# Rotary embedding with its pairs 64 partitions apart, in the linear attention of a four-layer kernel

## The reference, cut to the layer that the change touches

The kernel computes four residual layers over 16 batches of 512 tokens of width 128. The first begins with a linear attention with 16 heads of width 8; q and k get a rotary embedding and the map elu(x) + 1.

## Time and profile before

| what | value |
|---|---|
| time, median of 3 | 1526.29 us (1525.73 to 1536.03) |
| the profiled execution, its time and span | 1526.64 us, 1524.8 us |
| PE / DVE / ACT / POOL busy | 85% / 66% / 53% / 45% |
| mean granted TensorE clock | 0.94 |
| L344, POOL product of 128x512 | mean 1271 ns, x64 |
| L751, DVE masking of 128x512 from PSUM | mean 676 ns, x192 |

### The profile page before, as it was taken

The page is one execution under the profiler, slowest core; times in us unless marked ns, Lnnn a source line. Parts: engine busy times, 40 slices in busy tenths (PEclk is TensorE's granted clock), DMA queues, the critical chain, the costliest instruction groups (busy, mean ns, idle before and its releaser), DMA issues. The chain is left out here.

```text
span 1524.8 us, 34022 instructions
## 1 busy us (share of the span) xinstructions
PE 1296.3 (85%) x10546; PEld 1013.7 (66%) x10546; DVE 1003.6 (66%) x3454; ACT 801.9 (53%) x1647; POOL 689.2 (45%) x845
## 2 busy tenths in 40 slices
PE   3899999999983999999999992667399999749996
PEld 1566666666652888888888881556277776539996
DVE  3677878787844788888888884456467777512221
ACT  2344444444423766666666660455266666525553
POOL 2344444444420044353444535223557788426665
PEclk9999999999975999999999996899699999969998
DMA  2231313131103000000000001556401112169881
GB/s 76 35 42 23 41 21 41 21 41 21 28 2 83 1 8 16 7 14 7 7 14 7 14 8 43 148 168 179 137 25 56 56 58 61 43 230 314 261 259 35
DMA packets 61579, 101.02 MB, mean 66 GB/s; under 512 B 9698, under 2 KB 36331, under 8 KB 61120
## 3 DMA queue, kind: packets, MB, share of 16 engines
q1 hardware_dynamic: 51648, 78.58, 20.1%
q0 software_dynamic: 9856, 21.52, 4.6%
HBM read 62.96 MB, written 29.75 MB: 61 GB/s over the span
## 5 line engine op out<-in xcount | busy, mean ns | idle before, releaser
L1138 DVE TENSOR_TENSOR m_Sl<-m_S,m_Sh 128x512 fp32r<-128x512 f32 x256 | 175.0, 693 | 32.5 <-ACT m_S L1050 27.6
L1050 ACT ACTIVATE m_S<-PS,W 128x512 f32<-128x512 f32 x256 | 175.3, 685 | 33.6 <-PE PS L958 30.5
L1413 POOL DMA_INDIRECT rows<-r_row,r_posi x128 | 139.7, 1091 | 37.4 <-issue 37.3
L1399 POOL TENSOR_TENSOR r_soft<-r_euler,r_soft 128x32 f32<-128x32 f32 x16 | 86.8, 5427 | 133.0 <-DVE r_soft L1295 133.0
L1045 ACT ACTIVATE m_Sh<-PS,W 128x512 fp32r<-128x512 f32 x128 | 88.1, 689 | 105.9 <-PE PS L958 105.6
L751 DVE TENSOR_TENSOR am<-PS,C 128x512 f32<-128x512 f32 x192 | 119.4, 676 | 20.5 <-PE PS L443 20.5
L956 PE MATMUL PS<-m_HH,m_w1h 128*128 128x512 f32 x256 | 110.8, 433 | 14.2 <-DVE m_HL L1102 14.0
L1631 PEld LDWEIGHTS PS<-f_wt,f_hid 128*128 128x128 f32 x960 | 119.6, 192 | 4.0
L1631 PE MATMUL PS<-f_wt,f_hid 128*128 128x128 f32 x960 | 120.0, 276 | 0.0
L1620 PE MATMUL PS<-f_xT,f_wt 128*128 128x256 f32 x480 | 119.6, 387 | 0.0
L344 POOL TENSOR_TENSOR am<-am,C 128x512 f32<-128x512 f32 x64 | 81.3, 1271 | 78.1 <-ACT am L624 78.1
(11 more groups left out here) (245 smaller groups left out, 3222.1 us busy)
## 6 DMA issues: line engine op xcount, KB each, us to landing
f_wt<-wr SPq DMA_DIRECT2D x40, 578.0 KB, 4.6
f_row<-rows SPq DMA_DIRECT2D x40, 260.0 KB, 2.9
f_wt<-wr SPq DMA_DIRECT2D x40, 256.0 KB, 2.9
f_row<-rows SPq DMA_DIRECT2D x40, 132.0 KB, 2.1
mid<-f_res SPq DMA_DIRECT2D x40, 128.0 KB, 2.7
rows<-r_padding SPq DMA_DIRECT2D x16, 260.0 KB, 3.3
X<-x SPq DMA_DIRECT2D x16, 256.0 KB, 5.4
qr<-qphi SPq DMA_DIRECT2D x64, 64.0 KB
```

Of the source, the lines that this page charges most:

```text
L1050: nc.scalar.activation(S[:, n % 3, :], PS[:, n % 3, :], ACT.Silu, bias=w("b1")[:, n:n + 1]).then_inc(s_ready, 1)
L1138: nc.vector.tensor_tensor(Sl[:, n % 4, :], S[:, n % 3, :], Sh[:, n % 4, :].bitcast(F32), ALU.subtract).then_inc(sl_ready, 1)
L1413: nc.gpsimd.indirect_dma_start(out=self.rows, out_offset=bass.IndirectOffsetOnAxis(ap=self.posi[:, u, t:t + 1], axis=0), in_=self.row[:, u ...
```

```diff
--- before.py
+++ after.py
@@ -56,7 +56,7 @@
 def _columns():
-    for name, n in [("pw", P), ("q", P), ("qs", P), ("k", P), ("ks", P), ("v", P), ("o", P), ("gate", P),
+    for name, n in [("pw", P), ("q", P), ("k", P), ("v", P), ("o", P), ("gate", P),
                     ("moe_gate", MOE), ("dw", 3), ("b_gate", 1), ("ln_g", 1), ("ln_b", 1),
                     ("b1", MOE * MOE_CHUNKS), ("b2", MOE), ("router0", EXPERTS),
                     ("q1", P), ("k1", P), ("v1", P), ("router1", EXPERTS), ("br1", EXPERTS),
@@ -245,7 +245,7 @@
         xn_ready = sem("xn_ready"); xnT_psum = sem("xnT_psum"); xnT_ready = sem("xnT_ready")
         taps_made = sem("taps_made"); pw_psum = sem("pw_psum"); x1_ready = sem("x1_ready")
         delta_ready = sem("delta_ready")
-        qk_psum = sem("qk_psum"); qk_read = sem("qk_read"); rot_step = sem("rot_step"); exp_ready = sem("exp_ready")
+        qk_psum = sem("qk_psum"); qk_read = sem("qk_read"); rot_summed = sem("rot_summed"); exp_ready = sem("exp_ready")
         phi_ready = sem("phi_ready"); v_psum = sem("v_psum"); v_ready = sem("v_ready")
         kT_psum = sem("kT_psum"); ktok_ready = sem("ktok_ready")
         q_stacked = sem("q_stacked"); k_stacked = sem("k_stacked")
@@ -263,7 +263,7 @@
         block = ctx.enter_context(nc.Block())
         ident = c("ident")
 
-        COPIES = 16 * 4
+        COPIES = 16 * 8
 
         def diagonal(t, u, tile):
 
@@ -308,7 +308,10 @@
                 for which, (src, dst, signal) in enumerate([(qphi, qr, q_stacked), (kphi, kr, k_stacked)]):
                     sp.wait_ge(phi_ready, 2 * b + which + 1)
                     for j in range(4):
-                        sp.dma_start(dst[32 * j:32 * j + HD, u, :, :], src[32 * j:32 * j + 32, u, :]).then_inc(signal, 16)
+                        for o in range(2):
+                            to = 32 * j + HD // 2 * o
+                            sp.dma_start(dst[to:to + HD // 2, u, :, :],
+                                         src[64 * o + 16 * j:64 * o + 16 * j + 16, u, :]).then_inc(signal, 16)
 
             def steps(b, u, n, f, c_):
                 if n is not None:
@@ -358,6 +361,10 @@
                 nc.gpsimd.tensor_tensor(delta[:, 1 - u, 1:], x1T[:, 1 - u, 1:], x1T[:, 1 - u, 0:SEQ - 1],
                                         ALU.subtract).then_inc(delta_ready, 1)
 
+            def sum_rotated(f, n):
+                pool.wait_ge(qk_read, 2 * f + n + 1)
+                nc.gpsimd.tensor_tensor(rot[:, n, 0, :], rot[:, n, 0, :], rot[:, n, 1, :], ALU.add).then_inc(rot_summed, 1)
+
             def weigh_keys(f, u):
                 pool.wait_ge(kp_ready, f + 1)
                 after_previous(pool, den_psum, f)
@@ -367,7 +374,9 @@
                 if n is not None:
                     inverse_deviation(n, ln1_stats, mv, ve, ve1_done, rstd, rstd1_ready, shift, shift1_ready, xn_ready, negated)
                 if f is not None:
+                    sum_rotated(f, 0)
                     differences(f, u, c_)
+                    sum_rotated(f, 1)
                 if b is not None:
                     mask_last(b, 0)
                     keep_x1(b, u)
@@ -403,12 +412,8 @@
                 pe.wait_ge(x1_ready, b + 1)
                 after_previous(pe, qk_read, b, 2)
                 if since(b, 2):
-                    pe.wait_ge(am_ready, 12 * (b + (-1)) - (1 - n))
-                    if n:
-                        pe.wait_ge(raw_ready, 4 * (b + (-1)))
-                nc.tensor.matmul(PS[:, 1 + 2 * n, :], w(name), x1T[:, u, :], start=True, stop=True)
-                nc.tensor.matmul(PS[:, 2 + 2 * n, :], w(name + "s"), x1T[:, u, :],
-                                 start=True, stop=True).then_inc(qk_psum, 1)
+                    pe.wait_ge(am_ready, 12 * (b + (-1)) - (2 - n))
+                nc.tensor.matmul(PS[:, 1 + n, :], w(name), x1T[:, u, :], start=True, stop=True).then_inc(qk_psum, 1)
 
             def values(b, u):
                 for t in range(CT):
@@ -612,8 +617,9 @@
                 ins.then_inc(v_ready, 1)
 
             def exps(b, n):
-                act.wait_ge(rot_step, 6 * b + 3 * n + 3)
-                nc.scalar.activation(ex[:, n, :], rot[:, n, 0, :], ACT.Exp, bias=minus_one[:, 0:1]).then_inc(exp_ready, 1)
+                act.wait_ge(rot_summed, 2 * b + n + 1)
+                nc.scalar.activation(ex[:, n, :], rot[:, n, 0, :], ACT.Exp)
+                nc.scalar.activation(rot[:, n, 1, :], rot[:, n, 0, :], ACT.Relu).then_inc(exp_ready, 1)
 
             def raw_scores(b, t):
                 act.wait_ge(scores_psum, 16 * b + 4 * t + 4)
@@ -662,9 +668,10 @@
                     gate_tanh(c_)
                 if f is not None:
                     exps(f, 0)
-                    exps(f, 1)
                 if b is not None:
                     raw_scores(b, 0)
+                if f is not None:
+                    exps(f, 1)
                 if n is not None:
                     normalise(n)
                 if f is not None:
@@ -708,20 +715,17 @@
 
                 after_previous(dve, phi_ready, b, 2)
                 dve.wait_ge(qk_psum, 2 * b + n + 1)
-                nc.vector.tensor_tensor(rot[:, n, 0, :], PS[:, 1 + 2 * n, :], c("cos"), ALU.mult).then_inc(rot_step, 1)
-                nc.vector.tensor_tensor(rot[:, n, 1, :], PS[:, 2 + 2 * n, :], c("sin"), ALU.mult).then_inc(qk_read, 1)
-
-            def rotated(b, n):
-                dve.wait_ge(rot_step, 6 * b + 3 * n + 1)
-                dve.wait_ge(qk_read, 2 * b + n + 1)
-                nc.vector.scalar_tensor_tensor(rot[:, n, 0, :], rot[:, n, 0, :], 1.0, rot[:, n, 1, :],
-                                               ALU.add, ALU.add).then_inc(rot_step, 2)
+                nc.vector.tensor_tensor(rot[:, n, 0, :], PS[:, 1 + n, :], c("cos"), ALU.mult)
+                for o in range(2):
+                    at, to = slice(64 * o, 64 * o + 64), slice(64 - 64 * o, 128 - 64 * o)
+                    ins = nc.vector.tensor_tensor(rot[to, n, 1, :], PS[at, 1 + n, :], c("sin")[at], ALU.mult)
+                ins.then_inc(qk_read, 1)
 
             def phi(b, u, n, dst):
                 dve.wait_ge(exp_ready, 2 * b + n + 1)
                 after_previous(dve, (q_stacked, k_stacked)[n], b, COPIES)
-                nc.vector.scalar_tensor_tensor(dst[:, u, :], ex[:, n, :], 1.0, rot[:, n, 0, :], ALU.min,
-                                               ALU.max).then_inc(phi_ready, 1)
+                nc.vector.scalar_tensor_tensor(dst[:, u, :], ex[:, n, :], 1.0, rot[:, n, 1, :], ALU.min,
+                                               ALU.add).then_inc(phi_ready, 1)
 
 
             def prefix(b, u):
@@ -795,17 +799,16 @@
                 if c_ is not None:
                     divide(c_)
                 if f is not None:
-                    rotated(f, 0)
                     rotate(f, 1)
-                    rotated(f, 1)
-                    phi(f, 1 - u, 0, qphi)
                 if b is not None:
                     mask_scores(b, 0)
                     mask_state(b, 0)
                 if f is not None:
-                    phi(f, 1 - u, 1, kphi)
+                    phi(f, 1 - u, 0, qphi)
                 if c_ is not None:
                     close(c_)
+                if f is not None:
+                    phi(f, 1 - u, 1, kphi)
                 if b is not None:
                     invert(b)
                     mask_scores(b, 1)
@@ -2079,7 +2082,7 @@
 def _stacked_rows():
 
     p = np.arange(P)
-    return 32 * (p % 4) + HD * (p // 32) + p % 32 // 4
+    return 32 * (p % 4) + HD * (p % 64 // 16) + 2 * (p % 16 // 4) + p // 64
 
 
 def _constants():
@@ -2091,7 +2094,7 @@
     inv_freq = (np.float32(1.0) / np.power(np.float32(10000.0), np.arange(0, HD, 2, dtype=np.float32) / np.float32(HD))).astype(np.float32)
     theta = np.arange(SEQ, dtype=np.float32)[None, :] * inv_freq[(nat % HD) // 2][:, None]
     t["cos"] = np.cos(theta)
-    t["sin"] = np.sin(theta) * np.where(nat % 2 == 0, -1.0, 1.0)[:, None]
+    t["sin"] = np.sin(theta) * np.where(nat % 2 == 0, 1.0, -1.0)[:, None]
     t["tri"] = p[:, None] <= p[None, :]
     t["before"] = p[:, None] < p[None, :]
     t["block"] = nat[:, None] // HD == p[None, :] // HD
@@ -2113,8 +2116,7 @@
     col = lambda a: a.reshape(-1, 1)
     rows = lambda a: np.broadcast_to(a, (P, a.shape[-1]))
     t = {
-        "pw": i["L0_attn_w_pw"].T, "q": qkv[:P][nat].T, "qs": qkv[:P][nat ^ 1].T, "k": qkv[P:2 * P][nat].T,
-        "ks": qkv[P:2 * P][nat ^ 1].T, "v": qkv[2 * P:].T, "o": i["L0_attn_w_o"].T, "gate": i["L0_attn_w_gate"].T,
+        "pw": i["L0_attn_w_pw"].T, "q": qkv[:P][nat].T, "k": qkv[P:2 * P][nat].T, "v": qkv[2 * P:].T, "o": i["L0_attn_w_o"].T, "gate": i["L0_attn_w_gate"].T,
         "moe_gate": i["L0_attn_w_moe_gate"].T, "dw": i["L0_attn_w_dw"], "b_gate": col(i["L0_attn_b_gate"]),
         "ln_g": col(i["L0_attn_ln_g"]), "ln_b": col(i["L0_attn_ln_b"]),
         "b1": i["L0_attn_b1"].reshape(MOE * MOE_CHUNKS, P).T, "b2": i["L0_attn_b2"].T,
```

## The result

The change made the kernel slower: 1538.89 us median (1533.74 to 1544.72) against 1526.75 us for the kernel before, a ratio of 1.0079 with a 95% interval of 1.0065 to 1.0093. The profiled execution has a span of 1534.5 us, 9.7 us more than before, and a mean granted clock of 0.926 against 0.94.

A forecast was written before the change was run, and what follows sets the result against it. No engine was taken as full; a TensorE-VectorE relay bounds the linear attention's 25.7 us step. 14 steps at 1.0 us give 14 us, the start-up 2 us: 1526.3 - 16 = 1510 us, range 1502 to 1521.

The forecast's parts named there:

- The step that failed: Linear attention's steady step: k projection, GpSimd sums, ScalarE's Relus and twice as many copies fall into gaps, costing nothing.
- nothing is gained there: From the division to the next scores: these wait for k products; a second half product of 0.68 us replaces q's sum.
- The relay between TensorE and VectorE: Steady step of 25.7 us, no engine full: gate logits start near 321.95, not 322.95, so the chain gains 1.0 us.
- the right length for a half: Rotary products on VectorE: a second half product was estimated at the same 0.68 us as the removed sum of q.
- The start-up: Before the steady steps, where the projections are bare: the change gives 2 us.
- The doubled copies: Stacking copies, twice as many: they fall into gaps and add no time.
- The feared contention: GpSimd's sums stretch three VectorE instructions on the path: 1.8 us a step against 1.0 gained; slower by over 1%: 0.07.
- this rival: The strongest way to a slower kernel, VectorE instructions stretched beside GpSimd's sums: 1539 us; slower by over 1% had 0.07.

## Why the prediction was wrong

The prediction was 1510 us, a gain of 16 us; the measured time is 1538.89 us against 1526.75, a loss of 12 us.

**The main cause.** Dropping the second projections left TensorE waiting 1.55 to 1.79 us before the first scores of each batch in the steady steps, where it had waited about 0.5 us. After that longer wait the granted clock fell from 1.00 to 0.50 (2.4 to 1.2 GHz) for some 3 to 4 us in 7 of 12 steps, and such a step took 26.53 us in place of 24.99. Putting one useless matmul of 1.0 us into the wait took the kernel from 1538.89 to 1523.05 us (ratio to the kernel before 1.0079 and 0.9989, a gain of 13.7 us), with the twelve steps at 24.95 us on average and the clock at 1.00. The Trainium skill, in "TensorE: Matmul & The Clock Gate", section "A second HAM failure mode: psum-queue depth-cycling", tells of a kernel in which small idle times between groups of matmuls make the clock swing between its two levels, so that the time is lost to falling and rising again; this case's trace agrees, with 0.50 in the windows after the scores.

**The step that failed** is the one that let the k projection, of whose two matmuls one is dropped, "fall into gaps": it put the longer idle time of TensorE at nothing and took every matmul behind it at its old length. The prediction had read that the first scores wait for VectorE's k products, and that nothing is gained there; it did not ask what the extra idle time does to the speed of what follows. The runs showed in its place 1.5 us more in each of seven steps of twelve, 10.8 us together. The kernel before without the second projections and the waits in front of them, and with nothing else of the change, showed the same slow steps (five of twelve at 26.2 to 26.3 us) and took 1523.3 us; with a filler matmul it took 1513.51 us.

**The relay between TensorE and VectorE was read rightly, with its size too high.** The gate logits, which had stood behind both q projections, were to start near the end of ScalarE's writing of their input H, and with them everything up to the division was to come 1.0 us earlier in each step. The logits did start there, but the steps at full clock became only 0.66 to 0.70 us shorter, 24.95 to 24.99 for 25.65 us. About 0.2 us of the difference were lost in front of the division: in the step looked at, ScalarE's copy for it was done at 308.48 us, but VectorE was busy with its two half products of q until 308.68 and started the division at 308.71. Another 0.2 us went to the sine products of k: two halves on VectorE took 1.39 us together, where three whole masks in a row took 1.87 to 1.89 us, so the halves ran one after the other and the whole ones overlapped. From the division to the first scores it was 2.93 us, not 2.73, where nothing was to change. The prediction had the right length for a half (0.69 us, the same as for a whole) and missed the lost overlap. In "VectorE: DVE Perf Modes", section "Two Vector instructions with no wait between them", the Trainium skill has a model by which an instruction whose input or output starts in another group of partitions than the one before is held until the earlier ones are finished; the 1.39 us agree. No run here made the halves alone.

**The start-up was forecast 2 us shorter and came out 6.35 us longer** at the scores of the second batch. It was to be shorter because the dropped matmuls lie bare on its path, a term for which the prediction shows no row. The doubled copies were called free, but each occupies SyncE's queue for 0.66 to 0.69 us (eight took 5.26 to 5.52 us, four had taken 2.79 to 3.03 us), and the load of x for the third batch stood behind them: VectorE's statistics started 2.31 us later. Doubling the copies alone in the kernel before cost 0.26%, 4 us (interval 0.11 to 0.41%). Issuing the load a batch earlier in the changed kernel brought the first scores from 51.34 back to 47.80 us and the kernel to 1531.02 us. The remaining 3 us of the start-up go mainly to matmuls at the low clock, after a wait of TensorE of 6.93 us (2.13 before): from the first to the second batch's scores the mean granted clock is 0.83 in 27.50 us, against 0.93 in 24.51 us. The early load shortened that wait to 3.20 us and did not change this: 0.83 in 27.65 us.

**The feared contention did not come.** The strongest case for a slower kernel was that GpSimd's sums stretch VectorE's instructions, by 1.8 us a step, for 1539 us in all. In the steady steps the rotary products from PSUM kept 0.66 to 0.69 us beside them; only one 128x512 operation in the start-up, with both inputs in SBUF, took 1.55 us beside a sum. So that this rival's 1539 us is the measured time is luck: the mechanism was another, and its own terms, 1.8 - 1.0 = 0.8 us in each of 14 steps, add up to 1537.5 us.

**With both causes removed** (the filler and the early load) the changed kernel took 1517.32 us, ratio 0.9944 (0.992 to 0.9968), by the ratios 20.6 us under its own time. By its profiled execution, what keeps it from 1510 us is the steps, twelve of which gained 9.0 us together and not 12, and a start-up that stays behind: its scores of the second batch start at 79.75 us, against 72.49 in the kernel before. The filler has a part in that, as without it, with the early load alone, they start at 75.45 us.

**Left open.** Which of the steps fall to the low clock was not settled: waits of 1.55 and 1.62 us stand in front of steps at full and at half clock alike. Nor is it shown whether it is the length of the wait or the smaller amount of work around it that lets the clock fall: the extra matmul changes both, and no run puts it at another place of the step. The difference of the medians, 12.1 us, is above the 9.7 us of the profiled spans, because the profiled execution of the changed kernel, at 1536.43 us, lies 2.5 us below its median; whether the others have more slow steps no trace here shows.

## What to carry to other kernels

Before work is taken from TensorE, ask whether TensorE will end on a longer wait, and look at the granted clock of the windows behind that wait: here a gain of 0.7 us a step turned into a loss of 0.9 us in the steps whose clock fell, and one useless matmul in the wait was worth 13.7 us. When a transfer is split, look at what stands behind it in the same queue; eight more issues of 0.66 to 0.69 us each put off the issue of a load that had nothing to do with them by 5.3 us, and issuing that load a batch earlier removed the delay.

## What the runs showed of the hardware that was not expected

- A TensorE that is busy in nine tenths of the time (281.17 of 311 us in the steady steps) can still lose its clock to one wait: after waits of 1.35 to 1.79 us in each step of 25 us, the clock fell to 0.50 in 5 to 7 of 12 steps; with waits of 0.37 to 1.03 us in front of the scores it stayed at 1.00 in all of them. The fall shows about when the first scores end, not during the wait, and lasts some 3 to 4 us.
- In the steady steps the first 32 small score matmuls of a batch keep their 1.17 us, since they run while the clock is still 1.00; at 0.50, in the start-up, the same 32 took 2.09 us.
- Halving a DMA within SBUF from 64 to 32 KB hardly shortens the time that each occupies its queue, 0.66 to 0.69 us for 0.70 to 0.76 us, so twice as many take nearly twice as long to issue (5.26 to 5.52 us for 2.79 to 3.03 us).
